# High halves of modulated rows and of stacked keys: from VectorE's casts to a second ScalarE activation

### What is the reference?

```python
h = _layernorm(x, axis=-1) * (1 + ca) + sa
# inside the attention:
q = (h @ q_w.T + q_b).reshape(b, s, H, HEAD_DIM)
k = h @ k_w.T + k_b
v = h @ v_w.T + v_b
scores = jnp.einsum('bqhd,bkd->bhqk', q, k) / HEAD_DIM ** 0.5
scores = jnp.where(causal[None, None], -jnp.inf, scores)
out = jnp.einsum('bhqk,bkd->bqhd', softmax(scores), v)
x = x + ga * (out.reshape(b, s, H * HEAD_DIM) @ o_w.T + o_b)
h = _layernorm(x, axis=-1) * (1 + cb) + sb
x = x + gb * _L0_ffn_ref(h, ...)
```

### What was edited?

ScalarE reads each side bank of rows twice, first into the high half `ht[:, 0]` and then into `kv`, and releases the bank after the second. For the keys it writes the three copies in `kst` from the bank, and then `kv`. VectorE's two casts, and their waits, are gone; its subtractions stay.

```diff
@@ modulate (ScalarE)
                 r = side_filled(act, key)
-                nc.scalar.activation(kv[:, i % 2 * HALF:(i % 2 + 1) * HALF], side[:, r, :], ACT.Identity,
-                                     bias=mod[:, 0, k, b:b + 1], scale=mod[:, 1, k, b:b + 1]).then_inc(side_free[r], 1)
+                for out in (ht[:, 0, k, h * HALF:(h + 1) * HALF], kv[:, i % 2 * HALF:(i % 2 + 1) * HALF]):
+                    last = nc.scalar.activation(out, side[:, r, :], ACT.Identity, bias=mod[:, 0, k, b:b + 1], scale=mod[:, 1, k, b:b + 1])
+                last.then_inc(side_free[r], 1)
@@ keys_values (ScalarE)
                 r = side_filled(act, key)
-                nc.scalar.activation(kv[:, h * HALF:(h + 1) * HALF], side[:, r, :], ACT.Identity, bias=kvb[:]).then_inc(side_free[r], 1)
+                at = slice(h * HALF, (h + 1) * HALF)
+                nc.scalar.activation(kst[0:96, key[1] % 2, at], side[0:96, r, :], ACT.Identity, bias=kvb[0:96])
+                nc.scalar.activation(kv[:, at], side[:, r, :], ACT.Identity, bias=kvb[:]).then_inc(side_free[r], 1)
@@ split_rows (VectorE)
                 side_taken(dve, key)
-                chain.link(nc.vector.tensor_copy(ht[:, 0, k, at], kv[:, i % 2 * HALF:(i % 2 + 1) * HALF]))
                 nc.vector.tensor_tensor(ht[:, 1, k, at], kv[:, i % 2 * HALF:(i % 2 + 1) * HALF], ht[:, 0, k, at].bitcast(F32),
                                         ALU.subtract).then_inc(ht_lo, 1)
@@ stack_keys (VectorE)
                 side_taken(dve, ("kv", b, h))
-                chain.link(nc.vector.tensor_copy(kst[0:96, b % 2, at], kv[0:96, at]))
                 nc.vector.tensor_tensor(kst[32:64, b % 2, at], kv[32:64, at], kst[32:64, b % 2, at].bitcast(F32), ALU.subtract).then_inc(kst_ready, 1)
```

### Where does the old version spend its time?

One profiled execution on the slowest core, in us unless ns is written; L12 is line 12 of the kernel. 1 busy time (PEld: TensorE's weight loads), 2 busy tenths in 40 slices (PEclk: granted clock), 3 DMA queues, 4 the chain that ended last, 5 costly groups with the idle time before them and its releaser, 6 DMA issues.

```text
span 1980.6 us, 39650 instructions
## 1 busy us (share of the span) xinstructions
PE 1902.7 (96%) x15040; PEld 1582.5 (80%) x15040; DVE 1392.6 (70%) x3247; ACT 833.0 (42%) x1551; POOL 462.1 (23%) x525
## 2 busy tenths in 40 slices
PE   6999999999999999999999999999999999999998
PEld 3677777777777667667888789999999999999997
DVE  6788787777668666684467797777676777767755
ACT  3366455555555554473222442333333323333221
POOL 2244455445444444362010010010000100101000
PEclk8899999999999999999999999999999999999999
DMA  7432243333332455635347989778788797887884
GB/s 228 131 97 67 77 122 102 94 82 96 107 109 60 130 167 172 221 123 177 138 138 281 359 312 347 286 288 333 287 314 323 294 345 287 291 329 290 330 306 165
DMA packets 118709, 416.19 MB, mean 210 GB/s; under 512 B 26349, under 2 KB 39917, under 8 KB 104313
## 3 DMA queue, kind: packets, MB, share of 16 engines
q1 hardware_dynamic: 106856, 363.27, 53.7%
q10 hardware_dynamic: 11664, 50.40, 6.7%
HBM read 318.16 MB, written 61.10 MB: 191 GB/s over the span
## 4 chain that ended last, share of the span: by engine, by line
PE 46%; DVE 5%; ACT 2%; DMA 1%; issue 1%; SPq 0%; POOL 0%; DVEq 0%; ACTq 0%
PE banks L1810 22%; PE banks L1900 15%; PE banks L1680 8%; PE banks L1776 1%; DVE ln_stats L1254 1%; PE banks L1770 1%; DMA upgate_items_dram<-items_ring 1%; DVE x_normed L1266 0%; DVE y L1379 0%; DMA upgate_raw<-in_w_ug 0%; ACT silu_gate L911 0%; ACT y_split L896 0%; ACT L911 0%; ACT L917 0%; DVE out_sb L1451 0%
## 5 line engine op out<-in xcount | busy, mean ns | idle before, releaser
L1900 PE MATMUL banks<-d_ring,y_split 128*128 128x512 f32 x1536 | 377.6, 393 | 1.9 <-DVE y_split L1399 1.9
L1007 ACT ACTIVATE probs<-banks 128x512 f32<-128x512 f32 x576 | 314.8, 600 | 149.6 <-PE banks L1946 145.7
L1900 PEld LDWEIGHTS banks<-d_ring,y_split 128*128 128x128 f32 x1536 | 281.9, 188 | 56.6 <-DVE y_split L1399 2.1
L1810 PE MATMUL banks<-h_t_split,items_ring 128*128 128x256 f32 x2280 | 321.2, 284 | 1.9 <-DVE both L1356 1.9
L1810 PEld LDWEIGHTS banks<-h_t_split,items_ring 128*128 128x128 f32 x2280 | 299.0, 191 | 13.7 <-ACT h_t L822 4.0
L1734 PE MATMUL banks<-k_stack,q_stacks 96*128 96x512 f32 (+3 forms) x768 | 255.5, 376 | 26.7 <-DVE max_all L1166 12.4
L1946 PE MATMUL banks<-q_stacks,k_stack 98*128 98x512 f32 (+3 forms) x768 | 254.2, 373 | 4.5 <-DMA q_stacks<-neg_max_rows 3.9
L1810 PE MATMUL banks<-input_sums,items_ring 128*128 128x256 f32 x1710 | 236.2, 283 | 0.0
L1108 POOL TENSOR_TENSOR probs<-probs 128x1024 f32<-128x1024 f32 x64 | 153.4, 2396 | 334.0 <-ACT probs L1007 334.0
L1978 PE MATMUL banks<-probs,values 128*32 128x128 f32 (+1 forms) x3328 | 222.8, 322 | 3.1 <-POOL probs L1128 3.1
L1810 PEld LDWEIGHTS banks<-input_sums,items_ring 128*128 128x128 f32 x1710 | 218.9, 192 | 0.0
(11 more groups left out here) (180 smaller groups left out, 2715.1 us busy)
## 6 DMA issues: line engine op xcount, KB each, us to landing
items_ring<-upgate_items_dram SPq DMA_DIRECT2D x94, 1792.0 KB, 7.3
d_ring<-down_split_dram SPq DMA_DIRECT2D x128, 512.0 KB, 8.1
q_stacks<-q_split SPq DMA_DIRECT2D x192, 128.0 KB, 2.9
upgate_raw<-in_w_ug SPq DMA_DIRECT2D x32, 512.0 KB, 4.8
upgate_items_dram<-items_ring ACTq DMA_DIRECT2D x8, 1792.0 KB, 7.5
upgate_items_dram<-items_made ACTq DMA_DIRECT2D x8, 1792.0 KB, 6.7
x<-in_x SPq DMA_DIRECT2D x32, 256.0 KB, 3.0
o_group<-o_and_sums SPq DMA_DIRECT2D x256, 32.0 KB
```

Source lines behind the costliest of these rows:

```text
L1007: nc.scalar.activation(pr[:, probs_slot(H, u), :], score_bank[:, at % SLOTS_SCORE, :], ACT.Exp, scale=SCALE).then_inc(exped, 1)
L1810: last = nc.tensor.matmul(item_bank(g, item), weights[:, a, item, k * P:(k + 1) * P], by_key(item_input(blk, item, m))[:, k, :], start=(k ...
L1900: last = nc.tensor.matmul(acc[:, t, :], ys[s][:, a, t * P:(t + 1) * P], dr[g % D_RING][:, m, :], start=(f == 0 and a + m == 0), stop=(f == ...
```

### How fast was the old version?

| | |
|---|---|
| median of three runs | 1978.73 us |
| the profiled execution: its own time, and its span | 1982.4 us, 1980.6 us |
| TensorE (PE) busy | 1902.7 us, 96% |
| VectorE (DVE) busy | 1392.6 us, 70% |
| ScalarE (ACT) busy | 833.0 us, 42% |
| GpSimd (POOL) busy | 462.1 us, 23% |
| chain that ended last: PE, DVE, ACT | 46%, 5%, 2% |
| TensorE busy, 12 to 50 us | 28.91 of 38.00 us |
| TensorE busy, 245 to 330 us | 82.82 of 85.00 us |
| TensorE busy, 560 to 655 us | 89.13 of 95.00 us |

### What did the forecast say?

TensorE was taken to bound the kernel outside the first 50 us. In the heads the removed casts and ScalarE's second read cancel, the start adds 0.5 us: about 1979.0 us, range 1975.0 to 1983.0.

### Did it help?

The kernel needs nearly the same time, 0.48% less.

| | before | after |
|---|---|---|
| median of 8 runs each | 1978.19 us (1975.44 to 1985.81) | 1969.22 us (1965.77 to 1973.32) |
| profiled execution: its own time, and its span | 1982.4 us, 1980.6 us | 1969.69 us, 1967.7 us |
| VectorE busy | 1392.6 us | 1365.5 us |
| ScalarE busy | 833.0 us | 858.1 us |

The ratio after to before is 0.9952, with a 95% interval of 0.9936 to 0.9968: about 9.5 us faster. The forecast was 1979.0 us and no change.

A forecast was written before the change was run, and what follows sets the result against it.

The forecast's parts named there:

- its waits are short: Outside the first 50 us TensorE, busy 96%, bounds the kernel; its waits are short where later batches' rows are modulated.
- The removal of the casts in the heads: In the attention heads, removing VectorE's casts, beside a small part of TensorE's 12.4 us of waits, gains 0.5 to 1 us.
- The cast was priced at its median: 32 VectorE casts removed, each counted at 428 ns; with 8 of about 0.9 us, some 21 us of VectorE.
- ScalarE's second read: In the heads, side banks released 0.78 us later per row tile and later exponentials cost 0.5 to 1 us.
- The start: Serial start: longer ScalarE row tiles delay the query weights' cast and the queries' split and transfer, costing about 0.5 us.
- The strongest way to the slower side: TensorE stands 0.3 us at each of 24 row tiles and 6 key halves, start 1 us: about 1989 us, 0.09.

### Why was the prediction wrong?

The main cause: the change took VectorE's casts out from between GpSimd's sums and the row maxima that free TensorE's banks, where nine waits of TensorE fell from 0.76 to 0.30 us. With the casts put back into the changed kernel, ScalarE's second writes left in, it took 1989.9 us instead of 1969.2. With only the 12 row tiles moved that end a head in batches 1 to 3, it took 1971.4 us against 1979.0 before. Of the 9.6 us by which the mean times differ, some 5.7 are shorter waits and a shorter start, by the traces, and 3.7 go with a higher granted clock (0.9886 against 0.9858, at 1.3 us for 0.001).

- Outside the first 50 us, the prediction said, TensorE bounds the kernel and its waits are short. Right: TensorE is busy 96% of the span before and after, and the whole gain is 0.5%. But the stated range was as narrow, 0.2% to either side, so short waits decided it.
- The removal of the casts in the heads was priced at 0.5 to 1 us. **This is the step that failed**: it measured 4.1 us at the head ends, and 4.8 us net in all heads with row tiles and keys. TensorE's 25 waits for maxima, 12.4 us in all, were taken as lying beside the casts only in small part. Nine of them, 0.74 to 0.82 us each and the longest of all, stood behind a cast that ended a head, 6.9 us together; with the cast gone they were 0.30 us each.
- The cast was priced at its median, 428 ns. The row of the cast read 393/428/1523 ns (least, median, most): 11 of the 32 casts took 1.51 to 1.52 us, because GpSimd's sum had begun just before. Eight of the nine waits stood behind such a cast; in front of the ninth an operation on the maxima had been held instead, for 1.17 us.
- ScalarE's second read was charged at 0.5 to 1 us, to cancel the gain. For the rows it was less: the bank was released 0.68 us later and not 0.78, and at a head's end VectorE stood behind GpSimd anyway; TensorE's wait for a row bank rose from 0.2 to 0.9 us, once, in the start. For the keys it was more, as TensorE's waits for that activation rose from 0.8 to 3.8 us. Three more waits of 0.9 us, for which the trace gave no releaser, were left out of the sum. There TensorE waited for the second key half to be split, by a cast of 1.56 and a subtraction of 1.65 us on VectorE; these waits went. The second read and the removal nearly cancel for the keys: with the keys alone changed the kernel was 1.4 us faster, corrected to the same clock.
- The start was to be 0.5 us longer. From the first products' transposes to the first maximum product it was 27.49 instead of 28.41 us. Its sum had a slip: 1.5 us behind 34.83 is 36.3 and not 36.8. Two activations of 0.78 us in a row were summed to 1.55 us, but the second starts 0.66 to 0.68 us after the first. Counted from those transposes (15.59 us before, 14.92 after), the query weights' cast starts 0.7 us later and not 1.5, and the first key bank is read no later than before. The cast of 1.39 us is gone, and the first key subtraction takes 0.74 us instead of 1.66. So VectorE's split of the queries, for whose transfer TensorE waits, ends 0.9 us earlier. The timeline after:

```profile
32.97 1.93 ACT L1055 ACTIVATE q_weights_split<-x_and_residual 128x2048 fp32r<-128x2048 f32 x1
...
36.07 0.74 DVE L1204 TENSOR_TENSOR k_stack<-kv,k_stack 32x512 fp32r<-32x512 f32 x1 [2.25 <-ACT kv L758]
...
42.41 0.74 PE L1735 MATMUL banks<-k_stack,q_stacks 96*128 96x512 f32 x2 [2.60 <-DMA q_stacks<-q_split]
```

  With the change in batches 1 to 3 alone the kernel took 1968.6 us, as fast as with the whole change, so this term was wrong in sign in the trace and without weight in the time.
- The strongest way to the slower side was TensorE standing 0.3 us at each of 30 places for ScalarE. At the 24 row tiles this did not come in the change as made; 12 waits of 0.3 us before the row transposes appear only where VectorE keeps its casts as well. At the 6 key halves it did come: TensorE's waits for ScalarE grew by 0.5 us each, the 3.0 us named above.
- The granted clock was in no term. By the slope between runs it goes with 3.7 of the 9.6 us. That it comes from the removed waits is argued, not shown: removing the keys' cast raised the mean clock from 0.9858 to 0.9892 and putting it back beside ScalarE's write left 0.9869, yet with only the 12 head-end tiles moved it rose only to 0.9864, although those waits were just as much shorter. Nor does TensorE's busy time in one place decide it: behind a 0.90 us wait for the keys the clock fell to 1.2 GHz in the profiled run before (busy 2.58 of 4.00 us), and behind the same wait of 0.91 us (busy 2.56 of 4.00 us) it stayed at 2.4 GHz with the head-end tiles moved. The cause of this part stays open.

### What carries over to other kernels?

Read the maximum of a row's durations beside the median: an operation that is sometimes 3.5 times as long may be held by another engine, as the cast here was by GpSimd, and if those are the cases with the bounding engine waiting behind them, they set its price, not the median. Then look in the timeline at what stands between the end of the other engine's work and the release that the bounding engine waits for; of the row tiles here only those in that place were worth moving: 12 of the 32 gave what all 32 gave. Where the trace names no releaser for a wait, look in the kernel for what the instruction waits for. Moving the casts to ScalarE, busy 42% of the span, cost little; doing them on both engines took 1989.9 us, more than either alone.

### What did the runs show of the hardware?

- In these traces a VectorE instruction with all operands in SBUF that starts just after a GpSimd sum waits it out whatever its size: a 128x512 cast took 1.52 instead of 0.43 us, a 128x512 subtraction 1.47 instead of 0.69, and the negation of 128x8 numbers 1.30 instead of 0.21. The maxima of 128x512, which read scores from PSUM, took 0.67 to 0.75 us with and without GpSimd at work.
- Two ScalarE activations of 128x512 in a row, each shown with 0.77 to 0.78 us in the median, start 0.66 to 0.68 us apart. The Trainium skill, page "ScalarE: Activation LUTs", section "What ACT_TABLE_LOAD costs", puts the overlap of back-to-back activations at about 93 ns; this trace agrees, with 0.10 to 0.12 us.
- On one core the mean granted clock differs between runs of the same kernel, from 0.983 to 0.989 in the 42 runs of before, and goes with most of their scatter: 1.3 us for 0.001.
